# A graph layer's dense weight matrix: from 391 scatters to 586 slots of one-hot matrix products

## The chip, the cores and the metric

One core of one Trainium2 chip runs the whole program. The time of a run is what the device needs for one execution, in microseconds (us); a kernel is told by the median of its runs.

## The reference

The program is two graph-convolution layers and a mixture-of-experts layer over 3125 nodes with 256 features, and 50000 edges that are sorted by their target `dst`. Cut to what matters here:

```
x = x + gnn(layernorm(x), src, dst, edge_weight, ...)      # two layers of:
    xw   = h @ W
    norm = dis[row] * ew * dis[col]                        # ew = clip(|edge_weight|, 1e-6)
    agg  = segment_sum(norm[:, None] * xw[row], col) + dis*dis*xw + b
    h    = relu(layernorm(agg) * g + be) + h               # deg = segment_sum(ew, col) + 1; dis = rsqrt(deg)
x = x + ffn(layernorm(x), ...)                             # 16 experts, the best 2 of each token
```

The segment sum over edges is done as a product with a dense matrix of edge weights A, whose cell (source node, target node) holds the sum of `ew` over the edges between the two: agg = dis * (A^T (dis * xw)).

## The kernel before, in words

**Stage 1, the matrix.** Edges are taken in 196 super-blocks of 256. Two edges of a super-block can fall in one cell, so each super-block is compared with itself: TensorE spreads its keys over all partitions (`key_rows`, L1111), VectorE compares two super-blocks at a time (L698; ScalarE does 28 of the 98 pairs, L979 and L984), and TensorE sums the weights of equal keys (`weigh`, L1132). GpSimd writes the sums to the matrix in DRAM with 391 indirect DMAs of up to 128 cells (`place`, L487, L493), after SyncE has blanked 26 tiles of the matrix with DMAs of 1600 KB (L382). A super-block may span target tiles, so cells are written at a shifted row ("virtual" rows, 26 tiles instead of 25), and the shift is taken back later. Beside this run: the degrees by one-hot products of 8 columns (`one_hot`, L715; `degrees`, L1146), the layer norm of x (ScalarE L946, L950, L1001; VectorE `guard_h`), the products with W1 (`turn` L1154, `product` L1167), and the first of the matrix tiles (L1234).

**Stage 2, the two layers.** For each of 52 virtual tiles (26 per layer, the second in reverse order) SyncE loads the tile's 1600 KB into one of three ring places (L409), TensorE adds up 25 products of 128x128 with 128x256 in f32 (L1316), and the result is taken back to true rows: ScalarE and VectorE split it in three bf16 parts (`take_out`, `take_rest`, `take_low`), VectorE makes the shift matrix (`folding`, L789), and TensorE applies it by up to 9 bf16 products of 256 columns (`combine`, L1239, L1253). VectorE and ScalarE finish the tile (`finish_tile`, L811), and in layer 2 the experts are chosen for it (`choose`, `seat`, `turn_x2`, `gate`, `count`). Expert weights are loaded by SyncE in between and at the end.

**Stage 3, the experts, and stage 4, the sum.** `experts` (L1331) sends 58 blocks of 128 rows through their experts (`up` L1488, `down` L1505, `relu_h` L1648), rows fetched and sent by indirect DMAs on GpSimd; `combine` (L1702) adds, normalises and stores. Neither stage is changed but for the place of some expert loads.

What sets the order in stage 1 is a list written out by hand: for each super-block, `T_...` and `P_...` constants (L58 to L67) say which extra piece of work each engine does behind it.

Of the kernel before, what the change touches and what calls it, by code (L numbers as in the profile page):

```python
# [34 lines left out]
SBE = 2 * P  # L35
SFULL = E // SBE
SREST = E - SFULL * SBE
SBS = SFULL + 1
SC = -(-SBS // P)
SH = P // 2  # L40
SG = -(-SBS // SH)
COLS = SG * P
PAIRED = SBS // 2
CH = 4
CHUNKS = SBS // CH
VT = -(-(N + SFULL) // P)
VSIZE = NT * P * P
ARING, MRING, DRING, DG = 3, 3, 3, 8
KBANKS, ACT_BANK = 2, 2
CONSTS, LIMIT_CONSTS, LATE_CONSTS = 5, 8, 9 + 4 + 3 + 7  # L50
PAD_DST, MID, BIG = 3400, 1600.0, 3.0e38
PAIRS = -(-NT // 2)
DEG_COLS = [g * P + half * SH + c for g in range(SG) for half in range(2) for c in range(0, min(SH, SBS - g * SH), DG)]
HOT_FIRST, HOT_STEP = 4, 3
HOT_LAST = HOT_FIRST + (3 * len(DEG_COLS) - 1) // HOT_STEP
LOWS = -(-NT * P // 512)
LOW_CHUNK = 8
P_MEAN, P_SHIFT, P_DEG = 9, 22, HOT_LAST + 4  # L58
T_APPLY, APPLY_STEP, T_TAB, TAB_STEP, T_DEG = 46, 4, 88, 2, 2 * P_DEG
T_SCALE = max(2 * P_DEG + 6, T_TAB + TAB_STEP * NT + 2)  # L60
T_TILE, TILE_STEP = T_SCALE + 4, 2
P_GUARD = T_APPLY // 2 + 2

ACT_PAIRS = tuple(range(20, 54, 2)) + tuple(range(56, PAIRED - 1, 4))
DVE_PAIRS = tuple(p for p in range(PAIRED) if p not in ACT_PAIRS)
SIDE, PART_OPS, PART_SPAN = 6, 24, 13
SECONDS = 16 * (CH * ((CHUNKS + 1) // 2) - 1)  # L67

def by_act(p):  # L70
    return p in ACT_PAIRS

def part_pair(g, j):

    return 4 + (g - 1) * PART_SPAN + j // 2 + (j >= SIDE)

def hot_pair(i):
    return HOT_FIRST + (3 * i + 2) // HOT_STEP  # L80
# [14 lines left out]
HALVED, HALF_TILES = (23, 24, 25), 13  # L95
UPS_IN_TIME, UPS_LATE, DOWNS_LATE = (12, 13, 14, 15, 6, 7, 8, 9, 10, 11), (5,), (5, 6, 12)
IDS_FIRST = 10
PARTS, SPLIT_LAYERS = 3, 2
# [8 lines left out]
def program(nc, x, src, dst, edge_weight, gw1, gb1, gg1, gn1, gw2, gb2, gg2, gn2,  # L107
            gate_w, gate_b, ew1, eb1, ew2, eb2, gamma, beta, out):
    adj = nc.dram_tensor("weights_by_cell", (VT * VSIZE, 1), F32, kind="Internal").ap()
# [50 lines left out]
def gnn(nc, sem, g):  # L160
# [10 lines left out]
    def col(s, h):  # L171
        return (s // SH) * P + h * SH + s % SH

    with ExitStack() as ctx:
# [3 lines left out]
        RSIZE, TSIZE = ARING * (VSIZE // P), NT * D  # L178
        ring = w1[:, 0:RSIZE].rearrange("p (a f) -> p a f", a=ARING)
        second_rows = w1[:, RSIZE:RSIZE + TSIZE].rearrange("p (n d) -> p n d", d=D)  # L180
        low = w2[:, 0:NT * P + 1]
        h = w2[:, EXPERTS * KF * D - TSIZE:EXPERTS * KF * D].rearrange("p (n d) -> p n d", d=D)
        early = [NT * P + 2]

        def setup(n, dt=F32):
            words = n if dt in (F32, I32) else n // 2
            at = early[0]
            early[0] += words
            assert early[0] <= EXPERTS * KF * D - TSIZE
            a = w2[:, at:at + words]  # L190
            return a if dt == F32 else a.bitcast(dt)

        tab = [first_rows, second_rows]
        HALF = VSIZE // P // 2
        blank = w1[:, RSIZE:RSIZE + HALF]
        key_gap = w1[:, RSIZE + HALF:RSIZE + HALF + 4 * SBE].rearrange("p (s h q) -> p s h q", s=2, h=2)
        passed = w1[:, RSIZE + HALF + 4 * SBE:RSIZE + HALF + 4 * SBE + NT * P].bitcast(BF16).rearrange("p (c d) -> p c d", c=SC)
        xin = ring[:, 1:3, :].rearrange("p a f -> p (a f)").rearrange("p (n d) -> p n d", d=D)
        raw = ring[:, 0, :]
        e_int = raw[:, 0:1024].bitcast(I32).rearrange("p (g q) -> p g q", g=SG)  # L200
        e_f = raw[:, 1024:2048].rearrange("p (g q) -> p g q", g=SG)
        e_w = raw[:, 2048:2560].rearrange("p (g q) -> p g q", g=SG)
        bad_e = raw[:, 2560:3072].bitcast(I32).rearrange("p (g q) -> p g q", g=SG)

        key_part = sb("key_part", [P, SG, SBE], F16)
        pick = sb("pick", [P, SH], F16)
        ends_i = sb("ends_i", [P, SC, 2, 2], I32)
        block_of = setup(COLS)
        block_row = sb("block_row", [P, SC])
        block_i = sb("block_i", [P, 1], I32)  # L210
        fourth = sb("fourth", [P, 1])
        end_dst = sb("end_dst", [P, SC, 2])
        end_off = sb("end_off", [P, SC])
        edge_v = sb("edge_v", [P, SC, 2])
        edge_vi = sb("edge_vi", [P, SC, 2], I32)
        edge_hi = sb("edge_hi", [P, SC, 2])
        chunk_hi = sb("chunk_hi", [P, SC], BF16)
        chunk_sel = sb("chunk_sel", [P, P // CH], BF16)
        begun = sb("begun", [P, SC, VT], BF16)
        iota_vt = sb("iota_vt", [P, VT])  # L220
        chunks_i = sb("chunks_i", [P, 2, VT], I32)
        second_need = sb("second_need", [P, 2, VT], U16)
        top_v = sb("top_v", [P, 2, SC * P // CH], I32)
        even_need = sb("even_need", [P, SC * P // CH], U16)
        odd_need = sb("odd_need", [P, SC * P // CH], U16)

        key = setup(COLS)
        hi_f, shi, at_cell, rest = (setup(P) for k in range(4))
        v_i, s_i, d_i = (setup(P, I32) for k in range(3))
        cell = sb("cell", [P, COLS], I32)  # L230
        w_parts = setup(3 * COLS, BF16).rearrange("p (k c) -> p k c", k=3)
        dst_lo = setup(COLS, BF16)
        dst_hi = setup(COLS, BF16)
        lo_ref = setup(P * DG, BF16).rearrange("p (a b) -> p a b", b=DG)
        hi_ref = sb("hi_ref", [P, NT, DG], BF16)
        hot = sb("hot", [P, DRING, P, DG], BF16)
        hot_hi = sb("hot_hi", [P, 2, NT, DG], BF16)
        hot_w = setup(DRING * 3 * NT * DG, BF16).rearrange("p (r k n b) -> p r k n b", r=DRING, k=3, b=DG)
        unplaced = setup(2 * ROWTILES, I32).rearrange("p (r c) -> p r c", c=2)
        layer = sb("layer", [P, PARTS * D + 3 * P + 1 + 2 * 3 * P + 4 * D])  # L240
        same = layer[:, 0:(MRING + 1) * 2 * SBE].bitcast(BF16).rearrange("p (r s h q) -> p r s h q", s=2, h=2, q=SBE)
        w_cell = sb("w_cell", [P, CHUNKS, 2 * CH])
        deg = sb("deg", [P, NT])
        dis = sb("dis", [P, NT])
        ones_f = sb("ones_f", [P, 1])
        stats = sb("stats", [P, 2, 6])
        x_tot = sb("x_tot", [P, NT])
# [5 lines left out]
        v_of = sb("v_of", [P, VT])  # L253
# [4 lines left out]
        ov = layer[:, 0:2 * D].rearrange("p (k d) -> p k d", k=2)  # L258
        ov_parts = layer[:, 0:PARTS * D].bitcast(BF16).rearrange("p (k c d) -> p k c d", k=2, c=PARTS)
        reach = layer[:, PARTS * D:PARTS * D + 3 * P + 1]  # L260
        at = PARTS * D + 3 * P + 1
        fold_bits = layer[:, at:at + 2 * 3 * P].bitcast(BF16).rearrange("p (k q) -> p k q", k=2)[:, :, 0:3 * P]
        ov_rest = layer[:, at + 6 * P + 3 * D:at + 6 * P + 4 * D]
        fold = layer[:, at:at + 2 * 3 * P].rearrange("p (k q) -> p k q", k=2)
        u, y, z = (layer[:, at + 6 * P + k * D:at + 6 * P + (k + 1) * D] for k in range(3))
# [15 lines left out]
        late = hot[:, :, :, :].rearrange("p a b c -> p (a b c)").bitcast(F32)  # L281
        xt = late[:, 0:2 * D].rearrange("p (a d) -> p a d", a=2)
        x1s = late[:, 2 * D:3 * D]
        x2 = late[:, 3 * D:(3 + XRING) * D].rearrange("p (a d) -> p a d", a=XRING)

        pads, edges_first, edges_in, weights_first, weights_in, ends_in, x_in, small_in, consts = (
            sem(n) for n in ("pads", "edges_first", "edges_in", "weights_first", "weights_in", "ends_in", "x_in", "small_in", "consts"))
        blank_ready, picked_dst, late_consts, x_sums, x_mean = (
            sem(n) for n in ("blank_ready", "picked_dst", "late_consts", "x_sums", "x_mean"))
        blanked = [sem(f"blanked{k}") for k in range(2)]  # L290
        v = sem("vector_chain")
        ends_ready, weights_ready, turned_w, cols_ready, part_ready = (
            sem(n) for n in ("ends_ready", "weights_ready", "turned_w", "cols_ready", "part_ready"))
# [38 lines left out]
        def in_parts(k):  # L332
            return order(k)[0] < SPLIT_LAYERS
# [1490 lines left out]
```

## Time and profile before

| what | us |
|---|---|
| median of 3 runs (lowest, highest) | 1204.42 (1200.83, 1205.97) |
| span of the one profiled execution | 1561.2 |
| TensorE busy with products in it | 1135.8 |
| VectorE, GpSimd, ScalarE busy | 731.4, 601.3, 414.0 |
| stage 1 in it, up to the last scatter | about 611 |
| start of the first and the last product of the two layers (L1316) | 575.0, 1261.8 |

The profiled execution's own time is its span; nothing tells what lies around it. The span is 356.8 us above the median of the runs, so the profiled execution cannot be like the timed ones throughout. The page counts a product in f32 as two records. "issue" in a row is time in which an engine waited for nothing that the profile shows. Times in the timeline are from the span's start.

### The profile page before, as it was taken

The page shows a single profiled execution, that of the slowest core. Times are in us where ns is not written, and L with a number is a line of the kernel's source. Part 1 is how long each engine was busy: PE and PEld are TensorE (multiplying, and loading weights), DVE is VectorE, ACT ScalarE, POOL GpSimd, SP SyncE. Part 2 cuts the span into 40 slices and gives each one's busy share as a digit, 9 for nine tenths or more (in the row PEclk, how much of TensorE's full clock was granted, in tenths as well). Part 3 has the DMA queues.
Part 4 walks back from the last instruction along what each step waited for, and adds up shares of the span by engine and source line. Part 5 has one row for each costly group of instructions (what it writes and reads, how often), then busy time and mean ns, then how long its engine had stood idle before and what let it go on. Part 6 is the DMA issues. An engine that isn't in the chain of part 4 may idle for free. (4 is left out here: it accounts for less than half of the span.)

```text
span 1561.2 us, 20045 instructions
## 1 busy us (share of the span) xinstructions
PE 1135.8 (73%) x6589; PEld 956.1 (61%) x6592; DVE 731.4 (47%) x2103; ACT 414.0 (27%) x933; POOL 601.3 (39%) x659
## 2 busy tenths in 40 slices
PE   3334434463423344999999998999999947999986
PEld 2222322342312233888888877888888837999984
DVE  7444533221111110444444443777777774554546
ACT  4302433322312100122222221222222212343446
POOL 6576656666666664000000000122222234555544
PEclk9999999966655556999999998999999978999998
DMA  7995000300000011333333303554544465222227
GB/s 244 372 397 230 1 1 0 125 3 1 1 1 1 1 48 43 127 127 126 127 126 128 126 1 132 195 193 160 173 149 160 159 190 171 71 72 73 72 59 247
DMA packets 80164, 180.80 MB, mean 116 GB/s; under 512 B 29042, under 2 KB 58364, under 8 KB 74044
## 3 DMA queue, kind: packets, MB, share of 16 engines
q1 hardware_dynamic: 48792, 151.67, 27.2%
q0 software_dynamic: 19776, 15.76, 3.7%
q10 hardware_dynamic: 11492, 12.07, 2.4%
q8 instruction: 55, 0.90, 0.2%
q14 instruction: 49, 0.40, 0.1%
HBM read 122.12 MB, written 57.33 MB: 115 GB/s over the span
## 5 line engine op out<-in xcount | busy, mean ns | idle before, releaser
L493 POOL DMA_INDIRECT weights_by_cell<-w_cell,cell x391 | 386.3, 988 | 211.9 <-issue 193.7
L1316 PE MATMUL ps<-x_rows,w 128*128 128x256 f32 x1250 | 290.9, 386 | 25.4 <-issue 19.6
L1316 PE MATMUL ps<-w 128*128 128x256 f32 x1300 | 298.9, 383 | 1.1 <-ACT w L967 1.1
L1316 PEld LDWEIGHTS ps<-x_rows,w 128*128 128x128 f32 x1250 | 237.9, 194 | 60.4 <-issue 23.9
L1316 PEld LDWEIGHTS ps<-w 128*128 128x128 f32 x1300 | 239.6, 190 | 31.3 <-ACT w L967 2.5
L552 POOL TENSOR_TENSOR x_rows<-hot,beta_b 128x256 f32<-128x256 f32 x25 | 18.1, 722 | 588.3 <-DVE hot L842 588.3
L1142 PEld LDWEIGHTS ps<-w,layer 128*128 128x128 bf16 x784 | 54.8, 113 | 124.9 <-issue 99.8
L1142 PE MATMUL ps<-w,layer 128*128 128x3 bf16 x784 | 54.3, 172 | 96.5 <-issue 85.7
L1149 PE MATMUL ps<-w,hot 128*128 128x75 bf16 x400 | 73.2, 316 | 69.6 <-issue 69.4
L1114 PE MATMUL ps<-key_part,pick 128*128 128x256 f16 x196 | 56.0, 377 | 87.1 <-issue 40.9
L698 DVE TENSOR_TENSOR layer<-ps,w 128x1024 bf16<-128x1024 f32 x70 | 84.8, 1218 | 71.9 <-remote 62.8
L1502 PEld LDWEIGHTS ps<-xt,w1s 128*128 128x128 f32 x880 | 106.8, 192 | 5.0 <-issue 2.2
L1514 PE MATMUL ps<-w,hidt 128*128 (+1 forms) x464 | 109.8, 379 | 0.0
L1502 PE MATMUL ps<-xt,w1s 128*128 128x128 f32 x880 | 107.2, 275 | 1.9 <-ACT xt L1577 1.9
L727 DVE TENSOR_TENSOR hot<-w 128x1024 bf16<-128x1024 bf16 x50 | 34.4, 688 | 155.7 <-remote 148.4
L1652 DVE TENSOR_SCALAR hidt<-ps,b1t 128x128 f32<-128x128 f32 x232 | 65.3, 344 | 88.5 <-PE ps L1502 71.9
L979 ACT ACTIVATE w<-ps,w 128x256 f32<-128x256 f32 x112 | 43.8, 476 | 211.4 <-remote 139.8
L1149 PEld LDWEIGHTS ps<-w,hot 128*128 128x128 bf16 x400 | 51.0, 148 | 76.7 <-issue 76.7
L1417 POOL DMA_INDIRECT expert_rows_by_token<-yb,ids x58 | 57.4, 990 | 92.4 <-DVE yb L1667 92.1
L1514 PEld LDWEIGHTS ps<-w,hidt 128*128 128x128 f32 x464 | 83.6, 190 | 9.0
L1114 PEld LDWEIGHTS ps<-key_part,pick 128*128 128x128 f16 x196 | 16.6, 113 | 105.2 <-issue 53.8
L1175 PE MATMUL ps<-wmat,ht 128*128 128x256 f32 x200 | 67.0, 468 | 18.6 <-ACT x_rows L965 10.7
(246 smaller groups left out, 1525.2 us busy)
## 6 DMA issues: line engine op xcount, KB each, us to landing
w<-weights_by_cell SPq DMA_DIRECT2D x46, 1600.0 KB
weights_by_cell<-w SPq DMA_DIRECT2D x26, 1600.0 KB
w<-in_L_ffn_w_dram SPq DMA_DIRECT2D x32, 512.0 KB
weights_by_cell<-w_cell,cell POOLq DMA_INDIRECT x391
w<-in_x_dram ACTq DMA_DIRECT2D x1, 3072.0 KB
hot<-in_x_dram ACTq DMA_DIRECT2D x24, 128.0 KB
normalised_rows<-hot ACTq DMA_DIRECT2D x24, 128.0 KB, 6.8
out_dram<-w SPq DMA_DIRECT2D x24, 128.0 KB
```

The costliest lines, as they stand in the source:

```text
L493: pool.indirect_dma_start(adj[:, :], bass.IndirectOffsetOnAxis(ap=cell[0:m, c:c + 1].bitcast(U32), axis=0), w_cell[0:m, n, half * CH + j:h ...
L698: dve.tensor_tensor(same[:, d % MRING, :, :, :], bank(d % KBANKS).rearrange("p (s h q) -> p s h q", s=2, h=1).to_broadcast(wide), own.rear ...
L979: act.activation(key_gap[:, k, half, :], bank(ACT_BANK, k * SBE, (k + 1) * SBE), ACT.Abs, bias=key[:, c:c + 1], scale=-1.0).then_inc(apart, 1)
L1114: mm = pe.matmul(bank(at, k * SBE, (k + 1) * SBE), pick[:, j:j + 1].to_broadcast([P, P]), key_part[:, g, :], start=True, stop=True)
L1142: mm = pe.matmul(bank(4 + k % 2, a, a + 3), same[:, slot, s % 2, other, half * P:(half + 1) * P], w_parts[:, :, c], start=(other == 0), st ...
L1149: mm = pe.matmul(bank(6, 0, 3 * NT), hot[:, i % DRING, :, k], hot_w[:, i % DRING, :, :, k].rearrange("p a b -> p (a b)"), start=(i == 0 an ...
L1175: mm = pe.matmul(bank(6 if q else 3, 0, D), ht[:, i % 2, c, :], wmat[:, q, c, :], start=(c == 0), stop=(c == KD - 1))
L1316: mm = pe.matmul(bank(k % 2, 0, D), ring[:, place_of(k), s * P:(s + 1) * P], tab[q][:, s, :], start=(s == 0), stop=(s == NT - 1))
L1417: pool.indirect_dma_start(planes[:, :], bass.IndirectOffsetOnAxis(ap=ids[:, b % IDS, 1:2].bitcast(U32), axis=0), yb[:, b % 2, :], None).th ...
L1502: mm = pe.matmul(ph[s][:, f * P:(f + 1) * P], w, xt[:, s, c, :], start=(c == 0), stop=(c == KD - 1))
L1514: mm = pe.matmul(py[s], hidt[:, s, c, :], w, start=(c == 0), stop=(c == KF - 1))
L1652: ins = dve.tensor_scalar(hidt[:, s, c, :], ph[s][:, c * P:(c + 1) * P], bias, 0.0, ALU.add, ALU.max)
```

## The change

The super-blocks, key comparisons, scatters, blanked tiles, virtual rows and folding go. In their place:

- Edges are taken in 391 blocks of 128, nodes in 196 windows of 16. A **slot** is a pair of a block and a window in the order of both, 586 in all. Tables with one column per slot (`where`, `key`, `lows`, `w_of`) are made at the start: VectorE makes one-hot selections, TensorE multiplies the edge data by them, VectorE and ScalarE take the results out.
- Per slot VectorE makes one one-hot matrix `hv` of 400 columns (source tile x place in the window; one per-partition operand) and three `lw` of 128 columns (source row x one of three bf16 parts of the weight; two per-partition operands each), and for four slots at once the last 16 columns of `hv`. TensorE adds three products of 416 columns into one of four PSUM banks, chosen by a register; the last 16 columns give the degrees.
- Per window ScalarE copies the bank (416 columns) to a ring place and clears it, and does one piece of the layer norm's sums. GpSimd copies 128 columns per tile for the degrees. SyncE stores each finished tile (25 stores of 1600 KB).
- When the matrix is done: degrees (25 small products), square root, then the scaling of x on VectorE (`normalise`) and the 25 products with W1 in a row, which ran beside stage 1 before.
- Layers 1 and 2 run over 25 true tiles each, layer 1 from the last tile down. The last three tiles of stage 1 and of layer 1 stay in the ring. No fold, no split in parts: VectorE reads TensorE's sums itself.

The core of the diff: constants, then VectorE's, ScalarE's and TensorE's loops over slots and windows, TensorE's work behind them, SyncE's stores, and what is removed of the scatters and the folding.

```
+W = 16
+WINDOWS = -(-N // W)
...
+SLOTS = EBLOCKS + WINDOWS - 1
...
+COLS = NT * W
+FULL_COLS = COLS + W
...
+HRING, BATCH = 12, 4
...
+                for q in range(BATCHES):
...
+                    if at + m > HRING:
+                        dve.wait_ge(slot_done, at + m - HRING)
+                    dve.tensor_tensor(hv[:, r:r + m, COLS:FULL_COLS],
+                                      iota_f[:, 0:W].rearrange("p (a c) -> p a c", a=1).to_broadcast([P, m, W]),
+                                      where[:, at:at + m].rearrange("p (a c) -> p a c", c=1).to_broadcast([P, m, W]), ALU.is_equal)
+                    for s in range(at, at + m):
+                        dve.tensor_scalar(hv[:, s % HRING, 0:COLS], iota_h[:, 0:COLS], key[:, s:s + 1], None, ALU.is_equal)
+                        for k in range(PARTS):
+                            ins = dve.tensor_scalar(lw[:, s % HRING, k, :], iota_h[:, 0:P], lows[:, s:s + 1], w_of[k][:, s:s + 1],
+                                                    ALU.is_equal, ALU.mult)
+                        ins.then_inc(hots_ready, 1)
...
+                for w in range(WINDOWS):
...
+                    act.wait_ge(slot_done, act.snap(ends[half * BATCH + w % BATCH], min_val=1, max_val=SLOTS))
...
+                    act.activation(cells, bank(w % WRING, 0, FULL_COLS).rearrange("p (h q) -> p h q", q=W), ACT.Copy).then_inc(evacuated, 1)
+                    act.wait_ge(evacuated, w + 1)
+                    act.activation(bank(w % WRING, 0, FULL_COLS), zeros[:, 0:FULL_COLS], ACT.Copy).then_inc(cleared, 1)
+                    if 0 <= w - X_FROM <= 2 * NT:
+                        x_work(w - X_FROM)
...
+                    pe.reg_load(mine, place[0:1, q * BATCH:(q + 1) * BATCH, :])
+                    for s in range(q * BATCH, min(SLOTS, (q + 1) * BATCH)):
...
+                        pe.wait_ge(hots_ready, s + 1)
+                        pe.wait_ge(cleared, pe.snap(mine[2 * j + 1], min_val=1, max_val=WINDOWS))
...
+                        for k in range(PARTS):
+                            mm = pe.matmul(to, lw[:, s % HRING, k, :], hv[:, s % HRING, :], start=False, stop=(k == PARTS - 1), skip_group_check=True)
+                        mm.then_inc(slot_done, 1)
...
+                pe.wait_ge(cleared, WRING + WINDOWS)
+                degrees(0, DEG_EARLY)
+                turn(0)
+                degrees(DEG_EARLY, NT)
+                turn(1)
+                for i in range(NT):
+                    product(i)
+                    if i + 2 < NT:
+                        turn(i + 2)
...
+                for t in range(NT):
+                    sp.wait_ge(evacuated, min(PER_TILE * (t + 1), WINDOWS))
+                    sp.dma_start(adj[t * P:(t + 1) * P, :], ring[:, t % ARING, 0:TILE_COLS]).then_inc(stored[t % ARING], 16)
...
-                            pool.indirect_dma_start(
-                                adj[:, :], bass.IndirectOffsetOnAxis(ap=cell[0:m, c:c + 1].bitcast(U32), axis=0),
-                                w_cell[0:m, n, half * CH + j:half * CH + j + 1], None
-                            ).then_inc((seconds if half else firsts)[n % 2], 16)
...
-                        if s == (8 if order(k - 1)[0] else 7):
-                            combine(k - 1)
...
-UPS_IN_TIME, UPS_LATE, DOWNS_LATE = (12, 13, 14, 15, 6, 7, 8, 9, 10, 11), (5,), (5, 6, 12)
+UPS_IN_TIME, UPS_LATE, DOWNS_LATE = (12, 13, 14, 15, 5, 6, 7, 8, 9, 10), (11,), (10, 11)
```

## Rows read from the trace of the kernel before

**Rows 1.** The page: span, TensorE's busy tenths and its granted clock, 40 slices.
```profile
span 1561.2 us, 20045 instructions
PE   3334434463423344999999998999999947999986
PEclk9999999966655556999999998999999978999998
```
**Rows 2.** Busy time by stretch: us, busy (xinstructions) by engine, granted clock, DMA share, GB/s.
```profile
0.00:19.40 19.40, 3.94 (x33) 2.60 (x33) 15.51 (x56) 2.50 (x2) 11.14 (x38) 1.00 0.64 225
19.40:611.00 591.60, 241.08 (x1638) 170.32 (x1641) 176.39 (x374) 154.64 (x360) 386.30 (x391) 0.79 0.24 87
611.00:1262.10 651.10, 640.96 (x3268) 553.11 (x3267) 384.90 (x1144) 138.66 (x344) 60.58 (x75) 0.99 0.40 138
```
**Rows 3.** The scatters, grouped: busy us and mean ns of one, then GpSimd's idle time before.
```profile
L493 POOL DMA_INDIRECT weights_by_cell<-w_cell,cell x391 | 386.3, 988 | 211.9 <-issue 193.7 <-DMA weights_by_cell<-w 10.9 <-DMA weights_by_cell<-w_cell,cell 5.0
```
**Rows 4.** Timeline of TensorE where the scatters end: start us, us, then the instructions.
```profile
602.24 0.58 PE L1316 MATMUL ps<-x_rows,w 128*128 128x256 f32 x1 [2.20 <-issue]
...
619.23 10.96 PE L1316 MATMUL ps<-x_rows,w 128*128 128x256 f32 x50
630.02 1.15 PE L1253 MATMUL ps<-layer 128*128 128x256 bf16 x9
631.01 9.23 PE L1316 MATMUL ps<-x_rows,w 128*128 128x256 f32 x42
```
**Rows 5.** Timeline of TensorE, one tile of layer 1.
```profile
900.43 0.38 PE L1164 MATMUL ps<-ident,w 128*128 128x128 f32 x2
900.65 1.89 PE L1316 MATMUL ps<-x_rows,w 128*128 128x256 f32 x8
902.38 1.03 PE L1175 MATMUL ps<-wmat,ht 128*128 128x256 f32 x4
903.25 8.80 PE L1316 MATMUL ps<-x_rows,w 128*128 128x256 f32 x40
```
**Rows 6.** Timeline of VectorE: pairs of instructions in a row, nothing waited for.
```profile
12.86 0.16 DVE L662 CAST end_dst<-ends_i 128x2 f32<-128x2 int32 x1
12.93 0.16 DVE L663 CAST end_dst<-ends_i 128x2 f32<-128x2 int32 x1
14.63 0.50 DVE L675 TENSOR_SCALAR begun<-iota_vt,edge_hi,fourth 128x26 bf16<-128x26 f32 x2
27.56 0.25 DVE L719 TENSOR_TENSOR hot_hi<-hi_ref,w 128x200 bf16<-128x200 bf16 x1
27.73 0.69 DVE L727 TENSOR_TENSOR hot<-w 128x1024 bf16<-128x1024 bf16 x1
28.34 0.47 DVE L732 TENSOR_TENSOR w<-hot_hi,w 128x600 bf16<-128x600 bf16 x1
```
**Rows 7.** VectorE's forms with per-partition operands, and others: busy us, mean ns.
```profile
L675 DVE TENSOR_SCALAR begun<-iota_vt,edge_hi,fourth 128x26 bf16<-128x26 f32 x2 | 0.5, 296 | 0.0
L795 DVE TENSOR_SCALAR layer<-w,v_of 128x129 f32<-128x129 f32 x2 | 0.6, 281 | 0.0
L795 DVE TENSOR_SCALAR layer<-w,v_of 128x385 f32<-128x385 f32 x46 | 19.2, 417 | 0.0
L851 DVE TENSOR_SCALAR hot<-hot,small 128x256 f32<-128x256 f32 x25 | 10.5, 418 | 1.2 <-DVE small L847 0.3
L803 DVE TENSOR_TENSOR layer<-ps,layer 128x256 f32<-128x256 f32 x52 | 22.1, 426 | 83.8 <-ACT layer L1026 83.0
```
**Rows 8.** The same view: the folding products, and ScalarE's copies.
```profile
L1253 PE MATMUL ps<-layer 128*128 128x256 bf16 x444 | 56.9, 272 | 2.3 <-DVE layer L809 1.9 <-issue 0.3
L958 ACT ACTIVATE ht<-ps 128x256 f32<-128x256 f32 x50 | 19.1, 383 | 157.6 <-PE ps L1164 87.0 <-remote 69.6 <-issue 1.1
L1571 ACT ACTIVATE w1s<-w 128x1024 f32 x56 | 59.2, 1057 | 7.8 <-issue 5.7
L710 DVE COPY_PREDICATED w<-mark,zeros 128x512 f32<-128x512 int32 x12 | 8.8, 732 | 0.0
```

More of the change, by code:

```diff
@@ L34 @@
 LAST = N - (NT - 1) * P
[L35 to L51, printed above, removed]
-PAIRS = -(-NT // 2)
[L53 to L80, printed above, removed]
+EBLOCKS = -(-E // P)
+EFULL = E // P
+EREST = E - EFULL * P
+EG = -(-EBLOCKS // P)
+TAIL0 = (EG - 1) * P
+W = 16
+WINDOWS = -(-N // W)
+PER_TILE = P // W
+SLOTS = EBLOCKS + WINDOWS - 1
+HALF_SLOTS = SLOTS // 2
+COLS = NT * W
+FULL_COLS = COLS + W
+TILE_COLS = NT * P
+RING_COLS = TILE_COLS + P
+WRING = 4
+HRING, BATCH = 12, 4
+BATCHES = -(-SLOTS // BATCH)
+ARING = 3
+PAD_DST, BIG = 3400, 3.0e38
+PAIRS = -(-NT // 2)
+DEG_EARLY = 22
+X_FROM = 3
+assert SLOTS % 2 == 0 and WINDOWS % BATCH == 0
 BANKS, BANK = 8, 512
@@ new lines, in table @@
+        def table(n, dt=F32):
+            return part_of(table_space, "tables", TSIZE, n, dt)
+        where = table(SLOTS)
+        key = table(SLOTS)
+        lows = table(SLOTS)
+        w_of = [table(SLOTS) for k in range(3)]
+        place = table(2 * BATCH * BATCHES, U16).rearrange("p (s c) -> p s c", c=2)
+        last_slot = table(WINDOWS, U16)
+        place_i = table(SLOTS, I32)
+        iota_h = table(SLOTS, F16)
+        steps = table(WINDOWS)
+        hv = setup(HRING * FULL_COLS, BF16).rearrange("p (r c) -> p r c", r=HRING)
@@ new lines, in _ @@
+                link(dve.tensor_copy(window[:, :, :], window_i[:, :, :]))
+                link(dve.tensor_scalar(window[:, :, :], window[:, :, :], WINDOWS - 1.0, None, ALU.min))
+                link(dve.tensor_tensor(limit[:, :, :], window[:, :, :],
+                                       block_no[:, :].rearrange("p (a g) -> p a g", a=1).to_broadcast([P, 2, EG]), ALU.add))
+                for k in range(EG):
+                    ins = dve.tensor_scalar(begun[:, k, :], iota_h[:, :], limit[:, 0, k:k + 1], None, ALU.is_gt)
@@ new lines, in _ @@
+                link(dve.tensor_copy(parts["w0"], e_w[:, :, :]))
+                dve.wait_ge(v, did(dve.tensor_tensor(e_w[:, :, :], e_w[:, :, :], parts["w0"], ALU.subtract)))
+                link(dve.tensor_copy(parts["w1"], e_w[:, :, :]))
+                dve.tensor_tensor(parts["w2"], e_w[:, :, :], parts["w1"], ALU.subtract).then_inc(w_ready, 1)
+                for k in range(EG):
+                    ins = dve.tensor_scalar(ended[:, k, :], iota_h[:, 0:WINDOWS], window[:, 0, k:k + 1], None, ALU.is_ge)
@@ new lines, in _, with normalise @@
+                dve.wait_ge(x_roots, 1)
+                link(dve.reciprocal(rstd[:, :], rstd[:, :]))
+                link(dve.tensor_tensor(shift0[:, :], x_off[:, :], rstd[:, :], ALU.mult))
+                def normalise(k):
+                    w = min(2, NT - 2 * k) * D
+                    rows = h[:, 2 * k:2 * k + w // D, :].rearrange("p n d -> p (n d)")
+                    for t in range(2 * k, min(NT, 2 * k + 2)):
+                        ins = dve.tensor_scalar(h[:, t, :], xin[:, t, :], rstd[:, t:t + 1], shift0[:, t:t + 1], ALU.mult, ALU.add)
+                    link(ins)
+                    link(dve.tensor_scalar(mark[:, k % 2, 0:w].bitcast(I32), rows, 0.0, 0.0, ALU.mult, ALU.not_equal))
+                    dve.copy_predicated(rows, mark[:, k % 2, 0:w].bitcast(I32), zeros[:, 0:w]).then_inc(h_ready, 1)
@@ L1132, in weigh @@
-                def weigh(s):
-                    k, j = divmod(s, CH)
-                    if j == 0 and k >= 2:
-                        pe.wait_ge(w_ready, k - 1)
-                    p = s // 2
-                    slot = MRING if by_act(p) else DVE_PAIRS.index(p) % MRING
-                    for half in range(2):
-                        a = (half * CH + j) * 4
-                        for other in range(2):
-                            c = col(s, other)
-                            mm = pe.matmul(bank(4 + k % 2, a, a + 3), same[:, slot, s % 2, other, half * P:(half + 1) * P], w_parts[:, :, c],
-                                           start=(other == 0), stop=(other == 1))
-                    mm.then_inc(wsum_ps, 1)
@@ new lines, in _ @@
+                nothing = zeros[:, :].bitcast(BF16)
+                pe.wait_ge(begun_ready, 1)
+                for half in range(2):
+                    for j in range(EG):
+                        mm = pe.matmul(bank(half, 0, HALF_SLOTS), ones[:, :], begun[:, j, half * HALF_SLOTS:(half + 1) * HALF_SLOTS],
+                                       start=(j == 0), stop=(j == EG - 1))
+                mm.then_inc(table_ps, 1)
+                pe.wait_ge(sel_ready, 1)
+                make_table(1, ("d0", "d1"), (dst_ready, 1))
```

1204 lines of the change are left out of this document (389 added, 815 removed).

## The prediction

> **What bounds the kernel now.** I read the page first, for its engines and the clock by slices, then busy time by stretch, then the timelines where one stage hands over to the next. The timed runs have a median of 1204.42 us, the profiled execution a span of 1561.2 [rows 1]: 356.8 us more, and the first question is where they lie. From 611 to 1262 us TensorE is busy for 640.96 of 651.10 us at a clock of 0.99 [rows 2]. One tile there is 50 records in 619.23 to 630.02, 10.79 us [rows 4], 0.216 us a record of 256 columns, with nothing waited for. A timed run cannot be much faster there. Before 611 us TensorE is busy for 241 of 592 us, the clock is 0.79, and GpSimd issues 391 scatters of 988 ns with 211.9 us between them [rows 2, 3]. At the end of that stretch a product comes only every 2 to 3 us, without a wait that the profile shows, and right behind the last scatter the same products run back to back [rows 4]. So I put the whole excess in stage 1.
>
> A layer tile is due from the end of the second tile's products, 619.23 - 0.65 (6 folding products of 0.11) - 10.8 = 607.8 us. From there to the end are 1561.2 - 607.8 = 953.4 us, and 1204.4 - 953.4 = **251 us** are left for stage 1 of a timed run, with all that lies around the span. That is what the change must beat: 391 scatters there cost at most 0.64 us each, not 1.5.
>
> **What it removes.** Stage 1, 251 us (with what lies around the span, O, which no row shows: 0 to 15 us, I take 5). In the two layers, 444 folding products: 9 of them take 630.02 to 631.01, 0.11 us each [rows 4, 8], 48.4 us; one tile of 51 (the first ran in stage 1), 10.8 us; and of what is left in this stretch, 654.3 - 51*10.79 - 48.4 - 25*1.09 (turn and product, below) = 28 us of small products for the choice of experts and of waits, some 10, since the last tiles of layer 1 no longer go through a fold before layer 2 can begin. So 1262.1 - 607.8 = 654.3 becomes **585 us**. VectorE loses the folding too, and was not the bound there (384.90 of 651.10 us). Stages 3 and 4: 1561.2 - 1262.1 = 299.1 us, less some 3.5 for the last tile's split and fold, **295.6**. The loads of experts that move are covered by the same barrier as before; without cover one 512 KB load is some 3 us at 160 GB/s.
>
> **What it adds: the slots.** VectorE makes four instructions per slot, with per-partition operands.
> - *Two such operands* (`lw`). L675 is the nearest row: two of them, 26 columns, start at 14.63 and end at 15.13; one lasts 296 ns, so they start 0.50 - 0.296 = 204 ns apart [rows 6, 7]. Without such operands two small casts start 70 ns apart [rows 6]. So each operand costs about 60 ns, also back to back.
> - *Columns.* L795 takes 281 ns for 129 and 417 for 385, 0.53 ns a column in f32 [rows 7]. `tensor_tensor` takes 426 - 267 = 159 ns beside 256 columns at 1.04 ns in f32 [rows 7], and from 27.73 to 28.34, 610 ns, for 1024 columns with all operands of 2 bytes [rows 6]: half as much a column. No row shows this for `tensor_scalar`. Its bounds are 0.53 (no doubling) and nothing; I take half, 0.265, by the doubling that the other form shows.
> - `lw`: 204 - 26*0.53 = 190, + 128*0.265 = 224 ns, three of them 672. The rows' bounds are 190 and 258 each.
> - `hv`: one operand, 281 - 129*0.53 = 213, less the overlap of 88 with the next (296 - 204, about that of L719, 0.25 lasting and 0.17 apart [rows 6]) = 125, + 400*0.265 = 231 ns; bounds 125 and 337.
> - a quarter of one 64-column `tensor_tensor`: 32 ns.
>
> Sum 935 ns a slot, times 586: **548 us**. Bounds: 586*(3*190+125+32) = 426 and 586*(3*258+337+32) = 670.
>
> The other engines lie beside this. TensorE: 0.11 us for 256 bf16 columns [rows 4], so 0.177 for 416, 0.53 us a slot and 311 in all, at full clock. ScalarE: 383 ns for 256 columns, 1057 for 1024 [rows 8], 0.88 ns a column, so 0.52 + 0.56 us a window and 212 us, with 51 pieces of the norm of 0.6 us, 30 more: 242. Three slots pass per window, 2.8 us against 1.1 to 1.7. If VectorE were free, TensorE's 311 us would be next. SyncE's 25 stores of 1600 KB over 548 us need 75 GB/s; the blanking stores go.
>
> **Before and behind the slots.** The tables need some 30 VectorE instructions of 200 to 600 columns, 0.3 to 0.7 us each, behind a first load of 4 to 5 us and before ScalarE's last copy: 22 to 36 us, I take 28. At the end nothing covers what ran beside stage 1 before: 22 degree products before the first turn (4 us), the rest and the root (2 to 4), four pairs scaled by VectorE before the reciprocal (2 us a pair: two at 0.33 and a mark, then L710's 0.73 [rows 8]; 8 us), then 23 times a product and a turn, 903.25 - 902.38 + 0.22 = 1.09 us [rows 5]. 8.5 + 25 + 3 = **37 us**, in 32 to 45.
>
> **Sum**: 5 + 28 + 548 + 37 + 585 + 295.6 = 1499, against 5 + 246 + 953.4 = 1204.4 for the kernel before. The profiled execution of before is 357 us longer than this; that of the changed kernel, without stage 1's scatters, should have a span close to its time, **1500 us**.
>
> **Rivals.**
> 1. *The operands' cost hides* behind the instruction in front in a steady row. A slot is then 70 + 106 (`hv`), 3*(70 + 34) (`lw`) and 32, 520 ns on VectorE, and TensorE's 311 us bound it: 5+28+311+37+585+295.6 = 1262 us. Against it: L675's spacing. By the Trainium skill, "VectorE: DVE Perf Modes", the section on the TRN2 errata, an SBUF instruction costs 58 cycles and the columns over the mode's speed-up, and no term is there for an operand per partition; `hv` would be 165 ns, `lw` 94, and the slot 0.48 us, below TensorE's. The rows speak against that rule here. 10%.
> 2. *No doubling*: 0.53 ns a column. 670 us of slots, 1621 us in all. 13%.
> 3. *TensorE bounds the slots*, through half clock or the load of 8 registers every four slots. At half clock three products take 1.04 to 1.06 us, 621 us of slots, 1572 us; with a register load that is not covered (1 us per four slots) 1710. For it: 19.40 to 611 us shows 0.79. Against it: up to 280 us the clock was full with TensorE busy for under half of each slice [rows 1], here it would be 57%. [...] 10%.
> 4. *Not slower*: the excess of the profiled execution lies not in stage 1 alone, and stages 2 to 4 are shorter in timed runs. Then stage 1 of before is longer than 251 us, and removing it wins more. The change wins once B, stage 1 of before, is over 28 + slots + 37 - 73 = slots - 8: with 548 us of slots over 540, with TensorE's 311 over 303. For the second the 953.4 us behind stage 1 would have to be 57 less, where TensorE stands at 0.216 us a record and full clock for 651 us [rows 2, 4]. It gives 1196 us at B = 312. 4%.
> 5. *The change does not do what it says*, for example because slots wait for the bank to be cleared one by one: 0.53 + 1.1 us each. Four banks and a lag of a window speak against it. 3%, 1850 us.
>
> **How the numbers follow.** The forecast as such has 60%, with a range of its own of 1455 to 1550 (28 and 37 at their bounds, O, 30 ns a slot either way). The 8-in-10 range takes in rivals 2 and 3 and part of the bounds below: 1425 to 1655. A measurement tells about 0.5% here. Only rival 4 can come out below that: faster 0.03, same 0.01, slower 0.96.
>
> **What would show it.** In the changed profile: `lw` instructions starting 0.22 us apart and `hv` 0.23; VectorE nearly full from about 28 to 575 us; TensorE busy in that stretch by its records but waiting for VectorE; the clock at 1.00; the layers' first product some 37 us after VectorE's last `lw`; tiles of 10.79 + 1.09 = 11.9 us with a turn and a product (with the fold's 0.99 they took 12.9) and 10.8 bare; a span near the timed median. Wrong would be: `lw` at 0.1 us apart (rival 1), at 0.26 (rival 2), idle VectorE waiting for TensorE (rival 3), or two layers well below 585 us.

## The result, and the profile after

The changed kernel takes **1521.0 us** (median of 4 runs, 1519.8 to 1521.2), the kernel before 1205.2 us beside it (4 runs, 1200.8 to 1206.5): a ratio of 1.263, with a 95% interval of 1.261 to 1.266. The forecast was 1500 us in a range of 1425 to 1655. The profiled execution took 1521.0 us, with a span of 1519.3, so what lies around the span is 1.7 us, and the profiled execution is like the timed ones, which it was not before [rows 1].

The page of the changed kernel: span, busy tenths and TensorE's granted clock in 40 slices.

```profile
span 1519.3 us, 22256 instructions
PE   4666666666676677999999999999999929999986
DVE  7999999999999998233333344666666664555446
PEclk9999999999999998999999999999999969999998
```

VectorE is full from the second slice to the fifteenth, all the slots long, TensorE two thirds busy beside it; then TensorE is full, as in [rows 1]. By stretches (setup, the slots in two halves, what lies behind them, the two layers, experts and sum):

```profile
core 0: us, PE busy (x) PEld busy (x) DVE busy (x) ACT busy (x) POOL busy (x), PEclk, DMA share, GB/s
0.00:31.50 31.50, 14.18 (x70) 8.55 (x71) 20.68 (x48) 3.92 (x5) 6.04 (x32) 0.90 0.63 182
31.50:300.00 268.50, 175.26 (x856) 79.46 (x853) 268.50 (x1217) 123.44 (x293) 4.42 (x11) 0.95 0.16 68
300.00:582.00 282.00, 186.33 (x900) 85.16 (x900) 282.00 (x1273) 102.83 (x199) 7.28 (x14) 0.93 0.18 76
582.00:623.50 41.50, 38.99 (x207) 33.84 (x207) 26.06 (x59) 20.99 (x55) 0.47 (x1) 0.88 0.10 41
623.50:1221.80 598.30, 590.12 (x2833) 511.88 (x2831) 300.03 (x943) 97.89 (x245) 58.30 (x66) 1.00 0.42 148
1221.80:1519.30 297.50, 250.22 (x1648) 230.65 (x1648) 155.55 (x529) 117.76 (x227) 143.58 (x155) 0.92 0.37 117
```

VectorE is busy for 550.50 of the 550.50 us of slots. Its timeline at the first slot, and the groups behind it:

```profile
31.28 0.36 DVE L514 SCALAR_TENSOR_TENSOR x_rows<-ps,x_rows 128x196 uint16<-128x196 f32 x1 [2.96 <-PE ps L792]
31.56 0.21 DVE L523 TENSOR_TENSOR w<-w,x_rows 128x64 bf16<-128x64 f32 x1
31.69 0.32 DVE L527 TENSOR_SCALAR w<-x_rows 128x400 bf16<-128x400 f16 x1
31.93 0.75 DVE L529 TENSOR_SCALAR w<-x_rows 128x128 bf16<-128x128 f16 x3
32.60 0.31 DVE L527 TENSOR_SCALAR w<-x_rows 128x400 bf16<-128x400 f16 x1
...
35.31 0.21 DVE L523 TENSOR_TENSOR w<-w,x_rows 128x64 bf16<-128x64 f32 x1
```
```profile
L529 DVE TENSOR_SCALAR w<-x_rows 128x128 bf16<-128x128 f16 x1758 | 440.0, 303 | 0.0
L527 DVE TENSOR_SCALAR w<-x_rows 128x400 bf16<-128x400 f16 x586 | 182.2, 311 | 0.0
L809 PE MATMUL ps<-w 128*128 128x416 bf16 x1758 | 362.1, 361 | 190.1 <-DVE w L529 149.5
```

Three `lw` (L529) take 32.60 - 31.93 = 0.67 us, 0.22 each; `hv` (L527) 0.24; four slots 35.31 - 31.56 = 3.75, 0.94 a slot, never with idle time ahead. It is TensorE that waits, 190 us.

### The profile page after: what moved, and what is told of

It reads as the page before. It is cut to its first block and busy times, and to the rows that moved or that the text cites. A ratio compares the mean times of both kernels' runs of the same rounds, so it can differ in the third digit from the quotient of the medians.

```text
span 1519.3 us, 22256 instructions
## 1 busy us (share of the span) xinstructions
PE 1255.1 (83%) x6510; PEld 949.5 (62%) x6510; DVE 1052.8 (69%) x4066; ACT 466.8 (31%) x1021; POOL 220.1 (14%) x279
## 5 line engine op out<-in xcount | busy, mean ns | idle before, releaser
L809 PE MATMUL ps<-w 128*128 128x416 bf16 x1758 | 362.1, 361 | 190.1 <-DVE w L529 149.5
L529 DVE TENSOR_SCALAR w<-x_rows 128x128 bf16<-128x128 f16 x1758 | 440.0, 303 | 0.0
L809 PEld LDWEIGHTS ps<-w 128*128 128x128 bf16 x1758 | 165.0, 103 | 387.4 <-issue 297.1
L699 ACT ACTIVATE w<-ps 128x416 f32<-128x416 f32 x196 | 101.3, 517 | 319.7 <-PE ps L809 319.3
L527 DVE TENSOR_SCALAR w<-x_rows 128x400 bf16<-128x400 f16 x586 | 182.2, 311 | 0.0
L701 ACT ACTIVATE ps<-zeros 128x416 f32<-128x416 f32 x196 | 102.2, 521 | 6.2
L421 POOL TENSOR_TENSOR x_rows<-shared,beta_b 128x256 f32<-128x256 f32 x25 | 18.0, 722 | 574.9 <-DVE shared L585 574.9
L661 ACT ACTIVATE ht<-ps 128x256 f32<-128x256 f32 x50 | 19.0, 380 | 173.4 <-PE ps L823 173.4
L1166 ACT ACTIVATE xt<-ps 128x256 f32<-128x256 f32 x60 | 23.0, 383 | 142.0 <-PE ps L1074 142.0
L1000 POOL DMA_INDIRECT xb<-normalised_rows,ids x60 | 58.9, 982 | 25.6 <-PE ps L1074 16.3
```

Of the source, the lines that this page charges most:

```text
L527: dve.tensor_scalar(hv[:, s % HRING, 0:COLS], iota_h[:, 0:COLS], key[:, s:s + 1], None, ALU.is_equal)
L529: ins = dve.tensor_scalar(lw[:, s % HRING, k, :], iota_h[:, 0:P], lows[:, s:s + 1], w_of[k][:, s:s + 1], ALU.is_equal, ALU.mult)
L699: act.activation(cells, bank(w % WRING, 0, FULL_COLS).rearrange("p (h q) -> p h q", q=W), ACT.Copy).then_inc(evacuated, 1)
L701: act.activation(bank(w % WRING, 0, FULL_COLS), zeros[:, 0:FULL_COLS], ACT.Copy).then_inc(cleared, 1)
L809: mm = pe.matmul(to, lw[:, s % HRING, k, :], hv[:, s % HRING, :], start=False, stop=(k == PARTS - 1), skip_group_check=True)
L1000: pool.indirect_dma_start(xb[:, b % ring, :], None, x2_dram[0:N, :], bass.IndirectOffsetOnAxis(ap=ids[:, b % IDS, 0:1].bitcast(U32), axis= ...
```

## The experiments

Ten kernels were run on VectorE's and TensorE's share of a slot, one on the kernel before, one on layer 2. Times are medians; the medians of the kernel before beside them are 1201.7 to 1203.4 us.

**The kernel before without its scatters.** 1184.2 us (before: 1201.7; ratio 0.986, 0.983 to 0.989).

```
-                            pool.indirect_dma_start(adj[:, :], ..., w_cell[...], None).then_inc((seconds if half else firsts)[n % 2], 16)
+                            pool.sem_inc((seconds if half else firsts)[n % 2], 16)
```

> The kernel before, with its 391 scatters into the matrix left out (the cells stay blank, everything else is computed and waited for as before). Theory: in timed runs stage 1 takes 251 us and its scatters lie beside TensorE's 241 us of products there, so little is won, 1190 to 1205 us; and the 357 us by which the profiled execution was longer than the timed ones come from the scatters alone, so this kernel's profiled span lies within 10 us of its own time. Rival: the excess lies in stages 2 to 4 too; then the span stays above 1300 us, and stage 1 of before was longer than 251 us. Second rival: the scatters bound stage 1 in timed runs as well; then the time falls by 20 us or more.

```profile
span 1182.3 us, 19998 instructions
PE   3787898999999999997999999999991999999966
```

The span is 2 us from the time: the excess of 357 us came with the scatters alone, and it lay in stage 1 alone, since both profiles agree behind it. From the folding of one and the same tile to the end they take 931.2 us (from 630.02 on, [rows 4]) and 933.1 (from 249.23 on, without scatters). In timed runs the scatters cost 17.6 us, by the interval 13 to 20, a little more than the 0 to 14 that I gave them. Stage 1 of before is some 248 to 251 us (1201.7 or 1204.4 less 953.4), and some 231 remain without them. Rival 4 falls.

**One per-partition operand less in `lw`.** 1444.8 us.

```
-    dve.tensor_scalar(lw[...], iota_h[:, 0:P], lows[:, s:s + 1], w_of[k][:, s:s + 1], ALU.is_equal, ALU.mult)
+    dve.tensor_scalar(lw[...], iota_h[:, 0:P], lows[:, s:s + 1], None, ALU.is_equal)
```

> The changed kernel, with the three lw of a slot made by a comparison alone, so with one per-partition operand each instead of two (the edge weights are left out of the matrix). Theory: such an operand costs 60 ns even in a steady row, and VectorE bounds the slots: 3 x 0.060 x 586 = 105 us less, 1416 us, and lw starts 0.16 us apart. Rival: the cost lies in the columns and a fixed part of the instruction: no change, 1521 us.

**None.** 1444.2 us.

```
+    dve.tensor_scalar(lw[...], iota_h[:, 0:P], 5.0, 1.0, ALU.is_equal, ALU.mult)
```

> The changed kernel, with the three lw of a slot compared with a constant and multiplied by a constant, the same instructions with no per-partition operand (weights and source rows are left out of the matrix). Theory: lw falls from 0.22 to about 0.10 us, VectorE's slot to 0.23 + 0.03 + 3 x 0.10 = 0.57 us and TensorE's 0.53 is next, so the slots take 335 to 345 us and the time is 1305 to 1315 us. Rival: no change, 1521 us. If TensorE is then the bound by something dearer than its three products (the load of 8 registers, the clock), it is above 1330 us.

VectorE's timeline, first with one operand, then with none:

```profile
99.89 0.57 DVE L529 TENSOR_SCALAR w<-x_rows 128x128 bf16<-128x128 f16 x3
100.37 0.32 DVE L527 TENSOR_SCALAR w<-x_rows 128x400 bf16<-128x400 f16 x1
100.61 0.57 DVE L529 TENSOR_SCALAR w<-x_rows 128x128 bf16<-128x128 f16 x3
```
```profile
100.05 0.39 DVE L529 TENSOR_SCALAR w<-x_rows 128x128 bf16<-128x128 f16 x3
100.36 0.21 DVE L523 TENSOR_TENSOR w<-w,x_rows 128x64 bf16<-128x64 f32 x1
```

One `lw` goes from 0.223 to 0.16 to 0.103 us: 63 and 57 ns an operand (60 and 62 by the mean of all slots), as taken. But of 105 us only 76 came, and of the second operand's none. Something else stands at 1444 us, 0.81 us a slot (31.3 to 504.9 us). My expectation for "none", 1310, is a miss, and with it the prediction's sentence that TensorE's 311 us would be next.

**One product of three.** 1522.1 us.

```
-                        for k in range(PARTS):
-                            mm = pe.matmul(to, lw[:, s % HRING, k, :], ...)
+                        mm = pe.matmul(to, lw[:, s % HRING, 0, :], ...)
```

> The changed kernel, where TensorE makes one of the three products of a slot and VectorE still makes all three lw (the two lower parts of the weights are left out of the matrix). Theory: TensorE waits for VectorE in every slot, so 206 us less of products change nothing: 1521 us within 5. Rival: TensorE, its register load or the clearing of banks sits in the path: 1521 - 50 us or less.

As expected, TensorE's products are not in the path. Its clock fell to the lower level, 1.2 GHz, and that cost nothing either; in the layers it is back at 1.00 (the page's slices, then two stretches):

```profile
PEclk9555555555555555999999999999999969999998
31.50:300.00 268.50, 120.07 (x287) 30.44 (x284) 268.50 (x1217) 122.84 (x293) 3.75 (x11) 0.51 0.16 68
623.50:1221.80 598.30, 590.11 (x2835) 511.83 (x2835) 298.29 (x939) 98.96 (x248) 57.55 (x65) 1.00 0.43 148
```

**Two parts instead of three, on both engines.** 1438.1 us.

```
-                        for k in range(PARTS):
+                        for k in range(PARTS - 1):
                             ins = dve.tensor_scalar(lw[:, s % HRING, k, :], ...)
...
-                        for k in range(PARTS):
+                        for k in range(PARTS - 1):
                             mm = pe.matmul(to, lw[:, s % HRING, k, :], ...)
```

> The changed kernel with the weights in two bf16 parts instead of three: one lw and one product of each slot are gone (the lowest part of the weights is left out of the matrix). Theory: VectorE bounds the slots and one lw is 0.224 us in its row: 0.224 x 586 = 131 us less, 1390 us; TensorE's eight registers (0.81 us a slot with three products) lie just above VectorE's 0.71 then, so it may stop at 0.75 to 0.81: 1410 to 1444 us. Rival: lw's cost is mostly cover for something else: 1450 us or more.

83 us of the 131, and the stop at 0.79 us a slot that `b_no_operand` led to expect.

**What stands at 0.81 us a slot.** Two kernels on top of `b_no_operand`: registers of TensorE loaded for eight slots at once and early, 1463.9 us; and two products instead of three, 1439.6 us.

```
-                    pe.reg_load(mine, place[0:1, q * BATCH:(q + 1) * BATCH, :])
+                        if j == PB // 2:
+                            pe.reg_load(<the next 16 registers>, place[0:1, (q + 1) * PB:(q + 2) * PB, :])
```

> The kernel with no per-partition operand in lw (weights and source rows left out), and TensorE's bank registers loaded for eight slots at a time, in the middle of the eight before, instead of for four right before their first product. Theory: in b_no_operand TensorE bounds the slots with 0.81 us each (474 us in all), of which 0.53 are the three products, 0.57 to 0.6 us per four slots the register load (0.15 each), and the rest a longer stop of 2.2 us about every 24 slots. Half as many loads, started early, take away half to all of 0.15 x 586 = 88 us: 1356 to 1400 us. Rival: the gap every four slots is a wait for VectorE or for a cleared bank: 1444 us.

> The kernel with no per-partition operand in lw, and two of the three products of a slot on TensorE (weights and source rows left out, and the lowest part's product). Theory: TensorE bounds the slots there, one product of 0.177 us is in its path, so 0.177 x 586 = 104 us go, 1340 us; if the stop of 2.2 us comes with every so many instructions of TensorE and not with every 24 slots, it comes about every 35 slots and another 15 us go: 1325 us. Rival: something other than TensorE's row of instructions bounds it (ScalarE's clearing, VectorE at 0.57 us a slot): 1440, or not below 1310 us.

```profile
L802 PEldq TENSOR_LOAD <-x_rows x147: 1916/1921/4357, 28.6 to 581.2; - x147
```
```profile
L802 PEldq TENSOR_LOAD <-x_rows x74: 3783/3788/6422, 28.6 to 511.1; - x74
```
```profile
L693 ACTq TENSOR_LOAD <-x_rows x49: 879/1082/1136, 31.7 to 573.4; - x49
```
```profile
L1528 PEldq TENSOR_LOAD <-w_off x54: 297/301/498, 1315.6 to 1513.2; - x54
```

0.30, 1.08, 1.92 and 3.79 us for 1, 4, 8 and 16 registers: some 0.23 us for each further one, however they are bundled. The long ones are those beside a tile's store: in `b_no_operand` 24 of the 147 take 3.7 to 4.5 us, and each overlaps one. In `b_no_operand` the load that starts at 301.9 us takes 4.2 us, and the DMA view from 295 to 330 us (40 slices) has the store there:

```profile
L801 PEldq TENSOR_LOAD <-x_rows x6: 1918/1919/4159, 301.9 to 318.6; - x6
```
```profile
DMA  0000000599950000000000000000059889000000
```

By the Trainium skill, "Runtime: NRT & Kernel Launch", section "Instruction fetch mechanics", a register load costs about 200 ns a register even in bulk; the page speaks of loads from HBM, and these, from the core's own memory, come near it with 0.23 to 0.30.

**One register for four slots.** A record of the first window and three bits, taken apart by register arithmetic, on top of `b_no_operand`: 1441.3 us.

```
+                    pe.reg_load([rec], place[0:1, q:q + 1])
...
+                            pe.reg_alu(off, rec, 7 + j, ALU.logical_shift_right)
+                            pe.reg_alu(off, off, 1, ALU.bitwise_and)
+                            pe.reg_alu(want, wants[(s - 1) % (2 * BATCH)], off, ALU.add)
+                        pe.reg_alu(off, want, WRING - 1, ALU.add)
+                        pe.reg_alu(off, off, WRING - 1, ALU.bitwise_and)
+                        pe.reg_alu(off, off, BANK.bit_length() - 1, ALU.logical_shift_left)
```

> The kernel with no per-partition operand in lw (weights and source rows left out); TensorE's sequencer loads one register per four slots, a record of the first slot's window and three bits, instead of eight registers, and works out windows and banks with register arithmetic. Theory: in b_no_operand a load of 8 registers takes 1.92 us, 4.2 us while a tile is being stored, and one of 16 in h_registers 3.79, so each register costs 0.23 us of TensorE's sequencer, where nothing is issued: 0.47 us a slot, and that, not its products, made its 0.81. One register takes 0.30 us elsewhere in the trace. With it the products (0.53) and VectorE (0.57) are next: 1521 - 551 + 337 = 1307 us, up to 1350 if the arithmetic (about 22 instructions per four slots) is in the path. Rival: the loads only fill time in which the sequencer waits anyway, and something with a period of 2.85 us per four slots bounds it (the ring of 12 slots, the banks): 1444 us.

A miss by 90 us, and the queue shows why (the load, then a first slot's six register instructions):

```profile
L807 PEldq TENSOR_LOAD <-x_rows x147: 282/287/890, 29.3 to 501.8; - x147
```
```profile
L812 PEldq ALU_OP  x1: 36/36/36, 301.7 to 301.7; - x1
L817 PEldq ALU_OP  x1: 36/36/36, 301.8 to 301.8; - x1
L818 PEldq ALU_OP  x1: 36/36/36, 301.9 to 301.9; - x1
L819 PEldq ALU_OP  x1: 36/36/36, 302.0 to 302.0; - x1
L821 PEldq MOVE  x1: 29/29/29, 302.1 to 302.1; - x1
L822 PEldq FUSED_REGOPS  x1: 44/44/44, 302.2 to 302.2; - x1
```

The load is down to 0.29 us, but a register instruction that lasts 29 to 44 ns takes the queue for 0.1 (five steps in 0.5 us), and there are 27 of them in four slots (19 of arithmetic, and a MOVE and a FUSED_REGOPS a slot), 2.6 us. With the load that is 2.9 us, where the groups of 12 products start 3.07 to 3.15 us apart for the most part: one price was exchanged for another. The two add up in the same way in `b_no_operand`: 1.92 + 8 x 0.095 = 2.7 us for four slots, where the groups mostly start 2.82 to 2.89 us apart. And the queue is full there: a load lasts from 306.995 to 308.917, the eight register instructions follow from 308.975 on, and the next load starts at 309.824. But 1441 is also the rival's number; only `g_five` below rules the rival out.

**The whole kernel with lighter slots.** First all at once, with 16 registers: `lw` for four slots by two instructions without per-partition operands, the weights in two f16 parts (scaled by 1024, 22 bits instead of 24), and the count of layer 2 placed earlier (the last experiment below): 1433.8 us (ratio 1.190). Then with one register and its arithmetic: 1426.7 us (1.187). Then five registers for four slots, four banks and one number of cleared banks that covers all four, with no arithmetic: **1288.0 us**, ratio 1.071 (1.069 to 1.073).

```
+                    dve.tensor_tensor(hot[:, q % 2, :, 0:m], ref[:, :, 0:m], <lows of 4 slots>, ALU.is_equal)
+                    dve.tensor_tensor(lw[:, r // BATCH, :, :, 0:m], <hot>, <w_of of 4 slots, 2 parts>, ALU.mult)
...
-                    pe.reg_load(mine, place[0:1, q * BATCH:(q + 1) * BATCH, :])
+                    pe.reg_load(mine, place[0:1, q, :])
...
-                        pe.wait_ge(cleared, pe.snap(mine[2 * j + 1], min_val=1, max_val=WINDOWS))
+                        if j == 0:
+                            pe.wait_ge(cleared, pe.snap(mine[BATCH], min_val=1, max_val=WINDOWS))
```

> The changed kernel, whole, with four changes: lw for four slots at once by two instructions without per-partition operands (a comparison of 512 columns, a product with the weights of 1024 columns, slots innermost); weights in two f16 parts, scaled by 1024, instead of three bf16 parts, so two products a slot; TensorE's registers for eight slots, loaded early; the count of layer 2 early. Theory: VectorE takes (4 x 0.231 + 0.13 + 0.33 + 0.61) / 4 = 0.50 us a slot, TensorE 2 x 0.177 and 0.05 to 0.24 of loads and stops, 0.40 to 0.59; the slots take 292 to 345 us instead of 551, and with 16 us of the count the time is 1246 to 1299 us, still slower than the kernel before. Rival: VectorE's comparison and product with strided results go at 1.04 ns a column, 1.6 us more per four slots: 1480 us.

> The changed kernel, whole: lw for four slots at once without per-partition operands, two f16 parts, the early count, and one register per four slots. Theory: VectorE takes 0.50 us a slot (a row of four slots in g_batched took 2.02 us where it did not wait), so the slots take 295 us, up to 335 if TensorE's sequencer is the bound, and the time is 1507 - 551 + 295 = 1251 us, up to 1291. Rival: the register loads were not the bound: 1434 us. For all theories: not below the 1203 us of the kernel before, since 1507 - 551 + slots < 1203 wants slots under 247 us.

> The changed kernel, whole, as g_packed (lw for four slots at once without per-partition operands, two f16 parts, the early count), but with five registers loaded per four slots and no arithmetic on them: the four banks, and one number of cleared banks that covers all four slots. Theory, after k_packed: TensorE's sequencer is the bound of every one of these kernels, and it pays both for a load (0.23 us a register: 0.29, 1.08, 1.92, 3.79 us for 1, 4, 8, 16) and for each register instruction (0.095 us from start to start: MOVE, FUSED_REGOPS and ALU_OP). Eight registers and 8 such instructions give 2.7 to 2.85 us per four slots, one register and 24 of them 3.1. Five registers (1.25 us) and 5 instructions (0.48) give 1.75 us, 0.44 a slot, a little more while a tile is stored; VectorE's 0.505 is next, so the slots take 296 to 320 us and the time is 1507 - 551 + 296 = 1252 us, up to 1276. Rival: something else with about 0.8 us a slot bounds them, the ring of 12 slots or the hand-over of banks between TensorE and ScalarE: 1420 us or more.

The first two miss by what was not yet known of the queue; the third, written after it, misses its upper bound, 1276, by 12. From 1426.7 to 1288.0 only TensorE's register instructions, its waits for cleared banks and the table of numbers behind them change. The ring still has 12 slots, and the one wait is for the last of four banks, so it is the stricter: neither the ring nor the hand-over of banks was the bound. Its queue, and VectorE:

```profile
L821 PEldq TENSOR_LOAD <-x_rows x147: 1214/1218/3843, 27.5 to 361.0; - x147
```
```profile
206.51 1.04 DVE L544 TENSOR_SCALAR w<-x_rows 128x400 f16<-128x400 f16 x4
207.47 0.41 DVE L528 TENSOR_TENSOR w<-w,x_rows 128x512 f16<-128x512 f16 x1
207.81 0.68 DVE L548 TENSOR_TENSOR w<-w,x_rows 128x1024 f16<-128x1024 f16 x1
208.41 0.21 DVE L540 TENSOR_TENSOR w<-w,x_rows 128x64 f16<-128x64 f32 x1
...
212.38 0.23 DVE L540 TENSOR_TENSOR w<-w,x_rows 128x64 f16<-128x64 f32 x1 [1.89 <-PE ps L829]
```

Four slots are 2.04 us on VectorE, and about once per tile it stands still behind a register load that a store has stretched, to 3.8 us at most: 24 times, for 0.2 to 2.7 us. 147 times 2.04 are 300 us, and the waits are 32 in all, by the row of that instruction's group:

```profile
L540 DVE TENSOR_TENSOR w<-w,x_rows 128x64 f16<-128x64 f32 x146 | 31.8, 218 | 31.9 <-PE ps L829 31.9
```

With that the kernel is 219 us faster than with the early count alone, and still 7% slower than the one before.

**The count of layer 2.** 1507.4 us (1506.1 to 1508.9), 14 us less.

```
-                        if r >= 3 and p == 10:
+                        if r >= 3 and p == 3:
                             count(r - 3)
```

> The changed kernel, with TensorE's count of a tile in layer 2 placed in front of the fourth of the next tile's 25 products instead of the eleventh. Theory: in layer 2 VectorE's chain of 12.18 us a tile is the bound, 2.31 us of it idle until the count; with the count there in time it falls under TensorE's own 11.4 us, and 22 tiles x 0.75 = 16 us go: 1505 us. Rival: the chain is bound by the hand-overs between VectorE and ScalarE and the wait only moves to another place in it: 1521 us.

VectorE's wait in the changed kernel, and in this one:

```profile
1203.08 0.18 DVE L619 TENSOR_TENSOR rank<-ps,base 128x16 f32<-128x16 f32 x1 [2.31 <-PE ps L875]
1209.95 0.41 DVE L594 TENSOR_SCALAR shared<-shared,small 128x256 f32<-128x256 f32 x1
```
```profile
1186.22 0.17 DVE L619 TENSOR_TENSOR rank<-ps,base 128x16 f32<-128x16 f32 x1 [0.54 <-PE ps L875]
1193.10 0.41 DVE L594 TENSOR_SCALAR shared<-shared,small 128x256 f32<-128x256 f32 x1
```

With the count in time TensorE no longer waits in layer 2 and a tile takes 11.6 us (1193.10 to 1204.68) instead of 12.2. From their first product to the end of their last the two layers take 585.6 us (622.2 to 1207.8) instead of 598.3.

## Why the prediction was right, and where its terms were off

- **Sum.** Predicted 5 + 28 + 548 + 37 + 585 + 295.6, measured 1.7 + 31.5 + 551 + 41 + 598 + 297.5 = 1521. The terms err by -3.3, +3.5, +3, +4, +13 and +2 us: all but the first came out too small, and the layers make more than half of the miss.
- **The slots, 548: 551.** The step that decided the sign held in each of its parts: 60 ns an operand also in a steady row (63 and 57 by taking them away), 0.22 and 0.24 us for `lw` and `hv`, VectorE without a gap. Half a column's time with 2-byte data was a choice for `tensor_scalar`, taken from another form, and it came true: with one operand each, `hv` takes 0.233 us and `lw` 0.163 (`b_one_operand`), 0.26 ns for each of 272 more columns, where 0.265 was taken. The six such operands of the `lw` alone cost 0.36 us of a slot's 0.94. The rule beside rival 1 (the Trainium skill, "VectorE: DVE Perf Modes", the section on the TRN2 errata) has no term for them and does not hold here: it gives 0.094 us for an `lw`, which took 0.103 without such operands and 0.223 with two.
- **What would be next, 311: wrong.** "If VectorE were free, TensorE's 311 us would be next" left out TensorE's queue. It needs 0.81 us a slot, 474 in all, and only 77 us lay between VectorE and it. Rival 1's 1262 could not have come, either; it would have been 1444. Rival 3 had the right place, the register load, at half its size: its 1 us stands in no row, and 1.92 was measured. That this did not spoil the forecast is no merit of it: the queue's 2.85 us were hidden, since four slots last 3.75 us on VectorE.
- **Layers, 585: 598.** "VectorE was not the bound there" failed in layer 2. The count came behind the tenth product of a tile, VectorE's chain stood still for 2.31 us for it, and at 12.2 us a tile it ended later than TensorE's 11.4 to 11.6. Moving it forward gave back 13.6 us where 16 were forecast, and the layers then take 585.6 us, the 585 of the sum.
- **Behind the slots, 37: 41.** In the timeline of TensorE the 22 degree products (44 records) take 7.28 us instead of 4, and the first turns 0.67 us where later ones take 0.38, with the clock of that stretch at 0.88 on the mean:

```profile
585.90 7.28 PE L840 MATMUL ps<-ones_f,shared 128*128 128x1 f32 x44 [1.36 <-POOL shared L414]
593.04 0.67 PE L823 MATMUL ps<-ident,w 128*128 128x128 f32 x2
...
598.78 0.38 PE L823 MATMUL ps<-ident,w 128*128 128x128 f32 x2
```

- **Before the slots, 28: 31.5.** The last wait is 2.96 us for TensorE's last table (above, 31.28).
- **The clock, 1.00: 0.95 and 0.93** in the two halves of the slots. It cost nothing there: at 0.51 and 0.50, with one product a slot, the time is the same.
- **Rival 5's 1850 us** is not its own sum: 0.53 + 1.1 us for each of 586 slots are 955 us, 1906 in all. Nothing else hangs on it.
- **Before's side.** All of the change's loss rests on stage 1 of before being 251 us and not the 608 that its profile shows. The kernel without scatters bears that out: 1182 us by profile and 1184 by time.

What stays open: why a register load beside a 1600 KB store takes longer, by some 1.8 to 2.6 us for 5, 8 or 16 registers and by 0.6 for one (the two fall together; nothing was tried that takes the store away), and what made up stage 1's 231 us without scatters; VectorE is busy for 175 and TensorE for 173 of 211 us there.

## What to carry to other kernels

Before a change is costed against a profile, compare its span with the timed median, and find the stretch that holds the difference: here a stage of 608 us in the profile was one of 251. An operation that is made 586 times is costed by its start-to-start time with all its operands, not by its columns, and the same is done for the queue that feeds each engine: register loads and register arithmetic occupy it and show in no busy time. Wait for the last of a group once, rather than loading a number for each.

## What the runs showed of the hardware that was not expected

- A register load costs 0.23 us a register (0.30, 1.08, 1.92, 3.79 us for 1, 4, 8, 16), 1.8 to 2.6 us more beside a store of 1600 KB for 5 to 16 of them, and a register instruction of 29 to 44 ns occupies TensorE's queue for 0.095 us.
- Indirect scatters can make a profiled execution far longer than a timed one: with 391 of them the span was 357 us above the timed median. Without them span and time agree within 2 us.
- With one product of 416 columns per 0.94 us TensorE was granted 0.51 and 0.50 of its clock in the two halves of the slots; with three 0.95 and 0.93.
